# Last stage of a four-layer transformer kernel: centring matmul, gated feed-forward on GpSimd, scores tile by tile, end part reordered

**Profiler page.** The page is one execution under the profiler, slowest core; times in us unless marked ns, Lnnn a source line. Parts: engine busy times, 40 slices in busy tenths (PEclk is TensorE's granted clock), DMA queues, the critical chain, the costliest instruction groups (busy, mean ns, idle before and its releaser), DMA issues. The chain is left out here.

```text
span 718.9 us, 16168 instructions; the slowest of 8 cores (712.4 to 718.9 us)
## 1 busy us (share of the span) xinstructions
PE 573.9 (80%) x6656; PEld 348.4 (48%) x6656; DVE 501.4 (70%) x837; ACT 427.6 (59%) x777; POOL 106.3 (15%) x308
## 2 busy tenths in 40 slices
PE   4888889999888889999999734576586665688996
PEld 4446345655645444665644411344453433356675
DVE  5642777781473686783365489999999987897154
ACT  4353277685625357778536356678767767675443
POOL 6270015520121003400022000000000000000010
PEclk9999999999999999999999975799778768688999
DMA  8328400110083100100062130000000000000000
GB/s 238 125 74 158 138 2 25 30 43 17 1 150 112 46 2 25 50 24 3 1 112 28 58 136 0 1 1 1 1 1 2 1 0 1 2 2 1 2 0 8
DMA packets 15053, 29.15 MB, mean 41 GB/s; under 512 B 2431, under 2 KB 10628, under 8 KB 14340
## 3 DMA queue, kind: packets, MB, share of 16 engines
q1 hardware_dynamic: 14980, 28.12, 15.6%
HBM read 23.06 MB, written 5.05 MB: 39 GB/s over the span
## 5 line engine op out<-in xcount | busy, mean ns | idle before, releaser
L1846 DVE TENSOR_REDUCE mpart<-ring 128x1 f32<-128x400 f32 (+1 forms) x256 | 130.0, 566 | 29.1 <-PE ring L1574 28.0
L1754 ACT ACTIVATE prob<-x_ps 128x1024 f32<-128x1024 f32 (+1 forms) x112 | 102.8, 966 | 9.5 <-PE x_ps L1653 8.9
L2599 ACT ACTIVATE prob<-xa_ps 128x512 f32<-128x512 f32 (+2 forms) x107 | 61.6, 597 | 33.5 <-PE xa_ps L2227 24.1
L2223 PE MATMUL xa_ps<-neg_id,un 128*128 128x128 bf16 (+1 forms) x364 | 43.2, 253 | 39.1 <-ACT prob L2599 39.1
L2510 ACT ACTIVATE un<-s_sb 128x1601 fp8e4<-128x1601 f32 x31 | 47.7, 1540 | 43.1 <-DVE s_sb L2879 43.1
L1668 PE MATMUL av_ps<-prob,va 128*9 128x128 f32 (+1 forms) x1664 | 67.1, 276 | 0.4 <-ACT o_sb L1759 0.3
L1574 PE MATMUL ring<-k_st,q_st 64*128 64x400 bf16 (+1 forms) x256 | 59.1, 341 | 7.1 <-DVE mpart L1846 3.8
L2087 PE MATMUL ring<-k_st,q_st 128*128 128x400 bf16 (+1 forms) x128 | 43.4, 412 | 24.3 <-ACT s_sb L2520 19.3
L2870 DVE MAX8 mpart<-s_sb 128x8 f32<-128x1601 f32 x32 | 56.7, 1814 | 5.2 <-ACT s_sb L2520 5.2
L2520 ACT ACTIVATE s_sb<-ring 128x400 f32<-128x400 f32 (+1 forms) x128 | 58.8, 527 | 1.4 <-PE ring L2087 0.4
L2879 DVE MATCH_REPLACE8 s_sb<-m8b,s_sb 128x1601 f32<-128x1601 f32 x32 | 57.7, 1810 | 0.0
(11 more groups left out here) (446 smaller groups left out, 982.1 us busy)
## 6 DMA issues: line engine op xcount, KB each, us to landing
kc_dram<-k SPq DMA_DIRECT2D x36, 100.0 KB, 3.1
k_st<-kc_dram SPq DMA_DIRECT2D x4, 800.5 KB, 8.9
ctx_t<-in_ctxT SPq DMA_DIRECT2D x3, 800.5 KB, 4.2
w<-in_w SPq DMA_DIRECT2D x1, 2048.0 KB, 9.0
w<-in_w SPq DMA_DIRECT2D x1, 1856.0 KB, 20.1
w<-in_w SPq DMA_DIRECT2D x1, 1664.0 KB, 6.3
table<-in_rope SPq DMA_DIRECT2D x1, 1601.0 KB, 10.7
k_st<-kc_dram SPq DMA_DIRECT2D x4, 400.2 KB, 15.0
```

Source lines behind the costliest of these rows:

```text
L1754: nc.scalar.activation(prob[0:size, k % NPROB, :, 0:w], x_ps[0:size, 2 * (k % 2):2 * (k % 2) + 2, 0:w], ACT.Exp, scale=HEAD_SCALE).then_in ...
L1846: nc.vector.tensor_reduce(mpart[:, n % 4, 2 * hf + pl, c:c + 1], ring_ps[:, plan.at["s", n, i] % BANKS, 0:chunks[c][1]], AX.X, ALU.max).th ...
L2223: nc.tensor.matmul(x_ps[0:sizes[j], s % XBANKS, k * P:(k + 1) * P], un[:, n % 2, k, keys], p.neg_id[:], start=k == 0, stop=False, skip_gro ...
L2599: nc.scalar.activation(prob[0:size, s % NPROB, 0:w], x_ps[0:size, s % XBANKS, 0:w], ACT.Exp, scale=HEAD_SCALE).then_inc(g["exp"].sem, 1)
```

**Old kernel.**

| what | value |
|---|---|
| median of 3 runs | 722.37 us |
| the profiled execution's own time | 720.68 us |
| its span (slowest core) | 718.9 us |
| spans of the 8 cores | 712.4 to 718.9 us |
| busy in the span: PE / DVE / ACT / POOL | 573.9 / 501.4 / 427.6 / 106.3 us |
| from 575 to 628 us: PE / DVE / ACT / POOL busy | 32.51 / 42.26 / 35.88 / 2.10 us |
| from 628 to 664 us | 31.09 / 31.52 / 24.16 / 1.55 us |
| from 664 to 678 us | 13.34 / 0.52 / 8.38 / 0.00 us |
| from 678 us to the end | 32.99 / 19.64 / 15.06 / 3.58 us |

**Task.**

```python
# third layer, after its self-attention
h = _ln(x) * (1 + sc_mca) + sh_mca
q = (h @ w_q + b_q).reshape(B, L, H, D)
scores = jnp.einsum('bqhd,bkhd->bhqk', q, k) / jnp.sqrt(jnp.float32(D))
top_s, top_i = jax.lax.top_k(scores, TOPK)
attn = jax.nn.softmax(top_s, axis=-1)          # softmax of the 16 largest of 1601
o = ...                                        # attn times the gathered values
x = x + (o @ w_co + b_co) * g_mca
h = _ln(x) * (1 + sc_mlp) + sh_mlp
u = h @ w_m1 + b_m1
a, b = (u[..., :HID], u[..., HID:])            # HID = 512
x = x + (jax.nn.silu(a) * b @ w_m2 + b_m2) * g_mlp

# fourth layer: ln, attention over the context (one head of 128), router, experts, gate
nx = _layer_norm(x, ln_gamma, ln_beta)
weights = jax.nn.softmax((nx @ Wq) @ k3.T * 128 ** (-0.5))
combined = jnp.concatenate([nx, weights @ v3, anchor], axis=-1)
router_probs = jax.nn.softmax(combined @ router_W + router_b, axis=-1)
h = jax.nn.silu(einsum(combined, e_w1) + e_b1)                 # 3 experts
routed = jnp.sum((einsum(h, e_w2) + e_b2) * router_probs[..., None], axis=-2)
g = jax.nn.sigmoid(jax.nn.silu(combined @ gate_w1 + gate_b1) @ gate_w2 + gate_b2)
return x + g * (routed @ out_w + out_b)
```

**Patch.**

- Both norms: a constant matrix `centre` (identity minus the averaging matrix, built once on GpSimd) multiplies x, so TensorE gives x minus its mean directly. ScalarE squares it from PSUM and, in the steps, copies it to SBUF. The subtraction on VectorE is gone. In the steps the product with 1/std moves from VectorE to GpSimd.
- Gated feed-forward in the steps: all four blocks stand at one step, ScalarE adds the second half's bias, and GpSimd multiplies. ScalarE's tables are loaded 2 times in place of 4.
- Scores: the four chunks of one tile come one after another, where chunks of two tiles took turns. VectorE's first MAX8 of a pair waits for its own tile alone.
- The masks of the last two tiles are both made by VectorE (before: one by ScalarE, one by VectorE), and the last query placement (`mb`) is 3 steps earlier.
- End part: the first half's gate comes ahead of the second norm, table loads are moved, the biases of the experts' second product are added apart and earlier, the router's exponential comes before the gate's tanh with one table set for both, and the logits are read from PSUM.

```diff
+EXP_TANH = "exp_and_others"
...
-            self.put(self.sq, d0 + at + 1, m)
...
-            self.put(self.items, d0 + 6 + f // 2, ("m1a", f))
-            self.put(self.items, d0 + 6 + f // 2, ("m1b", f))
+            self.put(self.items, d0 + 6, ("m1a", f))
+            self.put(self.items, d0 + 6, ("m1b", f))
+            self.put(self.hidden, d0 + 6, f)
...
-        self.put(self.items, self.heads_from + 7, ("mb", NU - 1))
+        self.put(self.items, self.heads_from + 4, ("mb", NU - 1))
...
-    mark_at = {HEADS - 5: NU * HQ - 4, HEADS - 4: NU * HQ - 3, HEADS + 8: NU * HQ - 2}
+    mark_at = {HEADS - 5: NU * HQ - 4, HEADS - 4: NU * HQ - 3}
...
-            rest, hf = divmod(i, 2)
-            pl, c = divmod(rest, NCH)
+            tile, c = divmod(i, NCH)
+            pl, hf = divmod(tile, 2)
...
-            rest, hf = divmod(i, 2)
-            return n * HQ + rest // NCH * 2 + hf
+            return n * HQ + i // NCH
...
-                    pairs = [(p.const[:, C_MEAN, :], p.x[:, tokens(0)])]
+                    pe.wait_ge(g["zero"].sem, g["zero"].at(2))
+                    pairs = [(centre[:], p.x[:, tokens(0)])]
...
-                    pe.wait_ge(g["red"].sem, g["red"].at(nth["m1b", NF - 1]))
+                    pe.wait_ge(g["hid"].sem, g["hid"].at(NF))
...
                     if k % 2 == 0:
                         pe.wait_ge(g["rout"].sem, g["rout"].at(plan.nth["mb" if k else "m", n]))
-                    if k == 2:
-                        keep_warm(p, x_ps[:, s % XBANKS, :], 4)
-                    if k < G - 1:
+                    if k < 2:
                         pe.wait_ge(g["t16"].sem, g["t16"].at(n * HQ + k + 1))
                     else:
-                        pe.wait_ge(g["un_last"].sem, g["un_last"].at(1))
+                        pe.wait_ge(g["un_last"].sem, g["un_last"].at(k - 1))
...
-                nc.tensor.matmul(main[:, H:2 * H], p.const[:, C_MEAN, :], p.x[:, tokens(1)], start=True, stop=True).then_inc(t["mean"].sem, 1)
+                nc.tensor.matmul(main[:, H:2 * H], centre[:], p.x[:, tokens(1)], start=True, stop=True).then_inc(t["mean"].sem, 1)
...
-            def second(bank, c):
-
-                pe.wait_ge(x["sa"].sem, x["sa"].at(c + 1))
+            def second_bias(bank, c):
+
+                if c == 0:
+                    pe.wait_ge(x["sa"].sem, x["sa"].at(1))
                 at = V_OFF[3][0]["eb2"]
                 nc.tensor.matmul(bank[:, 0:E * H], p.const[:, C_ID, :], p.vec[:, 1, at:at + E, None].to_broadcast([P, E, H]), start=True, stop=False, skip_group_check=True)
+
+            def second(bank, c):
+
+                pe.wait_ge(x["sa"].sem, x["sa"].at(c + 1))
                 for e in range(E):
                     for m in range(2):
                         n = 2 * e + m
@@ -2421,23 +2427,23 @@
                 pe.wait_ge(t["hid"].sem, t["hid"].at(f + 1))
                 last = nc.tensor.matmul(main[:, 0:H], weight(p, layer, "m2", f), hid[:, f, :], start=f == 0, stop=f == NF - 1)
             last.then_inc(t["m2"].sem, 1)
+            gate2(xa_ps[:, 2, 3 * H:4 * H], 0)
             half(e_ps[:], "r", 0, 0, (1, 2))
             half(e_ps[:], "r", 0, 1, (0,))
             norm(1)
             half(e_ps[:], "r", 0, 1, (1, 2)).then_inc(x["r"].sem, 1)
             spread(1)
-            gate2(xa_ps[:, 2, 3 * H:4 * H], 0)
+            second_bias(x_ps[:, 0, :], 0)
             second(x_ps[:, 0, :], 0)
+            pe.wait_ge(x["th"].sem, x["th"].at(1))
+            offset(xa_ps[:, 2, :], A_AT, 4)
             pe.wait_ge(t["h"].sem, t["h"].at(2))
             nc.tensor.matmul(main[:, 3 * H:4 * H], w3["cq"], nx[:, tokens(1)], start=True, stop=True).then_inc(t["q3"].sem, 1)
-            pe.wait_ge(x["th"].sem, x["th"].at(1))
-            offset(xa_ps[:, 2, :], A_AT, 4)
-            half(xa_ps[:, 2, :], "a", 1, 0, (0,))
             pe.wait_ge(t["qb"].sem, t["qb"].at(1))
             for i in range(4):
                 c0, w = E_CHUNKS[i]
                 nc.tensor.matmul(ring_ps[:, i, 0:w], q_b[:], kt[:, c0:c0 + w], start=True, stop=True).then_inc(t["s3"].sem, 1)
-            half(xa_ps[:, 2, :], "a", 1, 0, (1, 2, 3))
+            half(xa_ps[:, 2, :], "a", 1, 0, (0, 1, 2, 3))
...
-                    pe.wait_ge(x["lg"].sem, x["lg"].at(1))
+                    pe.wait_ge(x["lgm"].sem, x["lgm"].at(1))
...
+            second_bias(ring_ps[:, 0, :], 1)
             pe.wait_ge(t["oq"].sem, t["oq"].at(1))
             nc.tensor.transpose(ring_ps[:, 3, H:2 * H], oq[:], p.const[:, C_ID, :]).then_inc(t["tf"].sem, 1)
             pe.wait_ge(t["o"].sem, t["o"].at(1))
             half(x_ps[:, 0, :], "b", 1, 1, (0, 1, 2)).then_inc(x["b"].sem, 1)
             half(xa_ps[:, 2, :], "a", 1, 1, (0, 1, 2, 3)).then_inc(x["a"].sem, 1)
             half(main, "r", 1, 1, (0, 1, 2)).then_inc(x["r"].sem, 1)
+            second(ring_ps[:, 0, :], 1)
             gate2(ring_ps[:, 1, 0:H], 1)
-            second(ring_ps[:, 0, :], 1)
...
                 if kind == "m1a":
-                    if i % 2 == 0:
+                    if i == 0:
                         nc.scalar.preload_act_table_set(SILU)
                     nc.scalar.activation(hid[:, i, :], src[:, 0:H], ACT.Silu, bias=vector(p, layer, "m1", i)).then_inc(g["rout"].sem, 1)
-                    if i % 2 == 1:
+                    if i == NF - 1:
                         nc.scalar.preload_act_table_set(LN_EXP)
+                    return
+                if kind == "mean":
+                    nc.scalar.activation(sqd[:], src[:, 0:H], ACT.Square).then_inc(g["sq"].sem, 1)
+                    nc.scalar.activation(xc[:], src[:, 0:H], ACT.Copy).then_inc(g["rout"].sem, 1)
+                    return
+                if kind == "m1b":
+                    nc.scalar.activation(hidb[:, i, :], src[:, 0:H], ACT.Identity, bias=vector(p, layer, "m1", NF + i)).then_inc(g["rout"].sem, 1)
                     return
                 if kind == "q3":
...
-                act.wait_ge(g["red"].sem, g["red"].at(nth["mean", m]))
-                nc.scalar.activation(sqd[:], xc[:], ACT.Square).then_inc(g["sq"].sem, 1)
...
+                act.wait_ge(t["mean"].sem, t["mean"].at(m + 1))
+                nc.scalar.activation(sqd[:], main[:, H:2 * H], ACT.Square).then_inc(t["sq"].sem, 1)
...
                 nc.scalar.activation(prob3[:, c0:c0 + w], ring_ps[:, i, 0:w], ACT.Exp, scale=SCALE3, bias=mx3[:, 1:2]).then_inc(t["p"].sem, 1)
-            nc.scalar.preload_act_table_set(SILU)
             for i in (1, 3):
                 k = len(key_tiles(i))
                 rows = sizes[4 * i + k - 1]
                 act.wait_ge(t["turn"].sem, t["turn"].at(i + 1))
                 nc.scalar.activation(pieces[i][0:rows, 0:k * P], ring_ps[0:rows, i, 0:k * P], ACT.Copy).then_inc(t["odd"].sem, 1)
+            nc.scalar.preload_act_table_set(SILU)
             act.wait_ge(t["tf"].sem, t["tf"].at(1))
             nc.scalar.activation(p.o_all[:, tokens(1)], ring_ps[:, 3, H:2 * H], ACT.Copy).then_inc(t["o"].sem, 1)
             expert_b(x_ps[:, 0, 0:3 * H], 1)
             expert_a(xa_ps[:, 2, :], 1)
+            nc.scalar.preload_act_table_set(EXP_TANH)
+            router(1)
             gate(ring_ps[:, 1, 0:H], 1)
-            nc.scalar.preload_act_table_set(LN_EXP)
-            router(1)

...
+            def norm_in(m):
+
+                pool.wait_ge(g["rstd"].sem, g["rstd"].at(m + 1))
+                nc.gpsimd.tensor_tensor(xc[:], xc[:], rstd[:], ALU.mult).then_inc(g["xn"].sem, 1)
...
+            nc.gpsimd.tensor_tensor(centre[:], p.const[:, C_ID, :], p.const[:, C_MEAN, :], ALU.subtract).then_inc(g["zero"].sem, 1)
...
+                for m in order.norm.get(k, []):
+                    norm_in(m)
+                for f in order.hidden.get(k, []):
+                    pool.wait_ge(g["rout"].sem, g["rout"].at(nth["m1b", f]))
+                    nc.gpsimd.tensor_tensor(hid[:, f, :], hid[:, f, :], hidb[:, f, :], ALU.mult).then_inc(g["hid"].sem, 1)
...
-                elif kind == "mean":
-                    ins = nc.vector.tensor_tensor(xc[:], p.x[:, tokens(0)], src[:, 0:H], ALU.subtract)
-                elif kind == "m1b":
-                    f = item[1]
-                    dve.wait_ge(g["rout"].sem, g["rout"].at(nth["m1a", f]))
-                    ins = nc.vector.scalar_tensor_tensor(hid[:, f, :], src[:, 0:H], vector(p, layer, "m1", NF + f), hid[:, f, :], ALU.add, ALU.mult)
...
-                dve.wait_ge(g["rstd"].sem, g["rstd"].at(m + 1))
-                nc.vector.tensor_tensor(xc[:], xc[:], rstd[:], ALU.mult).then_inc(g["xn"].sem, 1)
...
-                        dve.wait_ge(g["rout"].sem, g["rout"].at(nth["s", n, i - 1 + half]))
+                        dve.wait_ge(g["rout"].sem, g["rout"].at(nth["s", n, i - NCH * (1 - half)]))
...
-            q = NU * HQ - 1
             dve.wait_ge(g["x"].sem, g["x"].at((NU - 2) * NT))
-            dve.wait_ge(g["chain"].sem, g["chain"].at(8 * NPAIR))
```

(59 more changed lines are left out.)

**Effect.** Run time went down by 2.3%.

The changed kernel took 704.75 us (median of 4 runs, 704.08 to 707.13) against 722.38 us in the runs beside it: a ratio of 0.9769, 95% interval 0.975 to 0.9788, so 17.6 us faster.

The account below looks back on a forecast made before the run. The prediction took VectorE's top-k work as setting the pace until about 628 us, with ScalarE becoming the limit between masks. Terms 10.5 + 1.5 + 1 + 1.5 = 14.5 us took 722.4 to 707.9 us; it stated 707.5, range 701 to 715.

Parts of the forecast that it names:

- four terms: Gains of 10.5 us in the top-k work, 1.5 at the stage's start, 1 at the last masks, 1.5 in the end part.
- the 13 us that the prediction had first counted: Top-k work: four waits of 9.3 us, about 2.3 us of small operations and a 1.4 us wait for the mean, up to 13.
- VectorE's waits: Top-k work until about 628 us: root, SiLU and mean waits and small operations leave VectorE; 10.5 us counted as gained.
- ScalarE will not let all of that through: Between two masks in the top-k work: ScalarE's 3.66 us of slack goes, it becomes the limit; 10.5 of 13 us remain.
- The start: Start of the stage, VectorE waiting 5.2 us for scores: the first MAX8 needs four evictions, not eight; 1.5 us gained.
- The masks of the last tiles: After the last pair: the 1.53 us mask leaves ScalarE and idle VectorE makes it early; 1 us gained.
- The end part: Subtraction and late gate with its 1.28 us table load leave the second norm's path, expert work precedes the query; 1.5 us net.
- the tail, which was to give and take about equally: Reordered end of the end part: about equal gain and loss, since the early bias product stands before an awaited transpose.
- The strongest way to end slower: Eight feed-forward items at one step delay scores; two VectorE waits of 7 us give about 726 us; slower at all 0.04.

Follow-up runs that it names:

- all but the offload: The changed kernel with norms and gated feed-forward of the first half put back on VectorE, four table loads over two steps: 718.33 us, ratio 0.9938.

**Why the prediction was right.**

The direction and the range held, and each of its four terms had the right sign. One step failed, the one that made ScalarE the limit; it left the largest term 2.3 us too small, and a start and an end part put too high by 0.3 and 0.6 us made up for some of that, by chance. The sum of 14.5 us stands against 15.9 us in the stretches of the traces and 17.6 us in the measured time. With the 13 us that the prediction had first counted for this term its sum would have been 17 us, and the forecast 705.4 us. (The prediction's last line says 707.5 us where its sum gives 707.9 us.)

- **VectorE's waits, forecast at 10.5 us, measured at 12.8 us on average and 13.0 us on the slowest core: this is the main cause of the result.** VectorE was the pace-maker of the top-k attention, yet its list held the side work of the first 128 tokens, and it stood still until ScalarE had the root of a norm or a SiLU ready, four times, and once until TensorE had a mean: five waits of 10.7 us together on the slowest core, with about 2.3 us of small operations. With the norms and the gated product moved to TensorE, ScalarE and GpSimd, and nothing else changed, the kernel took 709.4 us in place of 722.3, 12.9 us less; with everything else changed and only this left out it took 718.33 us. In both kernels without the side work VectorE needs 229.7 to 229.9 us from its first MAX8 to its last MATCH_REPLACE8 on every core, without a wait of note; in both with it, 241.9 to 243.0 us.
- **The step that failed: "ScalarE will not let all of that through".** The prediction saw that the 3.66 us in which ScalarE idled before a mask would be used up, and they were: on the slowest core this mask came with no idle time, 3.09 us after its tile was ready, and the next one 5.85 us after. It then counted such lateness as lost time. But a mask only frees a buffer, which gets the scores of a tile that VectorE reached 13.0 us after the first of these masks began and 10.2 us after the second; it goes through the other two buffers meanwhile. In these traces a late mask cost nothing as long as the refill came before that. With two further table loads, 2.6 us more on ScalarE in that stretch, the two masks were 5.0 and 8.3 us late on the slowest core and VectorE never waited for scores; it waited 1.2 to 2.1 us for the output of the feed-forward itself. So ScalarE does have little to spare here, but through the side work's own chain, and the change stayed short of that edge.
- **The start, forecast at 1.5 us, measured at 1.2 us.** VectorE's wait for its first tile went from 5.28 to 4.07 us, and back to 5.24 us with the old order of the scores alone. The prediction counted eight copies before the first MAX8 of the old order; with chunks of two tiles in turns the first tile's last chunk is the seventh. Three copies fewer at 0.40 us each (twelve of them took 4.87 us) are the 1.2 us.
- **The masks of the last tiles, forecast at 1 us, measured at 1.16 us.** From the evidence attention's reciprocal to the last softmax's reciprocal it was 14.64 us on all cores before and 13.48 us on all cores after. That the masks alone did it is not shown. The change also drops four products that only kept TensorE busy there, which the prediction does not count. On TensorE of the kernel before, slowest core, they come first and the first product with the late mask second:

```profile
668.19 1.03 PE L167 MATMUL xa_ps<-place,id_bf 128*128 128x512 bf16 x4
669.05 0.39 PE L2247 MATMUL xa_ps<-neg_id,un 128*128 128x128 bf16 x4
```

ScalarE had the mask done at 667.01 + 1.53 = 668.54 us, and the product that needs it began 0.51 us later, behind the four. From the start of TensorE's product before them (selection of the heads' sums) to the masked product it was 2.30 us and is now 1.44 us; the other 0.3 us lie ahead of that, where the last query placement no longer stands. No run parts the three.
- **The end part, forecast at 1.5 us net, measured at 0.9 us.** From the reciprocal that opens it to the last sum it went from 38.02 to 37.13 us, on every core. The early gate worked: the second norm's output came 1.75 us earlier (15.54 us into the end part before, 13.79 after). Then the query's product waited behind the experts' second product and the bias blocks queued ahead of it, and 0.68 us of the lead were left when its copy began; the evidence part got it back to 1.40 us, and the bias product ahead of the transpose took 0.65 us, a cost that the prediction had named without a size. Before the router's exponential 0.34 us were won, and behind it 0.20 us lost, for a reason given below. So the tail, which was to give and take about equally, took 0.25 us (a lead of 1.14 us at the evidence scores' maxima, 0.89 us at the end), and the other 0.35 us are missing in what the early gate and the expert work ahead of the query come to together: 1.14 us where 1.5 us was forecast, with no price given for either alone.

The timeline of the changed kernel's end part, ScalarE, slowest core:

```profile
674.39 0.37 ACT L2666 ACTIVATE s_sb<-xa_ps,ls_hgb 128x128 f32<-128x128 f32 x1 [0.97 <-PE xa_ps L2380]
674.78 1.28 ACT L2682 ACT_TABLE_LOAD   x1
676.08 0.28 ACT L2647 ACTIVATE ls_sqd<-xa_ps 128x128 f32<-128x128 f32 x1
...
680.00 0.28 ACT L2685 ACTIVATE ls_q<-xa_ps 128x128 f32<-128x128 f32 x1 [2.35 <-PE xa_ps L2441]
```

The gate is now ahead of the table load, and the square of the second norm behind it; in the 2.35 us of the last row ScalarE waits for the query, and for 1.2 us of them the finished norm waits while TensorE is busy with expert work.

The strongest way to end slower, named as the eight feed-forward items at one step blocking TensorE and ScalarE together, did not come: TensorE waited 1.2 us there for ScalarE, and VectorE not at all. The 726 us given for it is not added up from rows; two waits of 7 us on top of the prediction's own 707.9 us would be 721.9 us.

**What to carry to other kernels.**

When one engine sets the pace, look in its list for operations that wait for a chain on other engines, not only for long ones: here 2.3 us of work carried 10.7 us of waits. Before counting a late release as lost time, ask when the buffer that it frees is needed; with two tiles in work and two in reserve, masks 3.1 and 5.9 us late were free. And what is moved off the pace-maker should not return through a later result that it must wait for: two table loads too many in that chain gave back 1.7 us on average, 0.5 us of it through a lower TensorE clock.

**What the runs showed of the hardware.**

**TensorE's clock made two kinds of cores.** The stretch from VectorE's last MATCH_REPLACE8 to the evidence attention's output held a wait of VectorE of 1.4 us on core 1 and 2.8 to 3.9 us on the seven others, in the same program. The windows of the changed kernel on core 0 and then core 1 (us, PE busy, PEld, DVE, ACT, POOL, PEclk, DMA share, GB/s), the same places counted from each core's mask:

```profile
629.60:633.60 4.00, 1.17 (x22) 0.67 (x22) 4.00 (x5) 3.93 (x7) 0.28 (x2) 0.98 0.00 0
633.60:638.60 5.00, 3.54 (x33) 2.13 (x34) 5.00 (x5) 3.52 (x6) 0.49 (x3) 0.50 0.00 0
638.60:643.60 5.00, 5.00 (x63) 4.12 (x62) 5.00 (x5) 3.15 (x6) 0.00 (x0) 0.83 0.00 0
```

```profile
630.30:634.30 4.00, 1.38 (x18) 0.87 (x22) 4.00 (x4) 3.97 (x7) 0.33 (x2) 0.77 0.00 0
634.30:639.30 5.00, 4.15 (x58) 2.65 (x50) 5.00 (x5) 4.26 (x7) 0.45 (x3) 0.84 0.00 0
639.30:644.30 5.00, 5.00 (x72) 4.00 (x72) 5.00 (x5) 3.23 (x7) 0.00 (x0) 1.00 0.01 3
```

In the first window TensorE was busy for only 1.2 to 1.4 of 4 us, while ScalarE did the evidence exponentials. On core 0 the granted clock was then 0.50 for 5 us, the lower of the two levels (1.2 GHz), and 0.83 after; on core 1 it had begun to fall earlier, and was 0.84 and 1.00. From the last MATCH_REPLACE8 to the last softmax's reciprocal core 0 took 18.56 us and core 1 16.68 us. Every kernel of this study has both kinds, and the cores of one execution differ by 2.1 to 3.0 us in this stretch, which no edit explains. On cores 0 and 2 of the kernel with four table loads the clock stayed at 1.00 throughout this stretch, and VectorE waited 1.4 us there. How many cores are of the quick kind differs too: one of eight in the changed kernel and five of eight in the one with all but the offload, so that the stretch has a mean of 18.47 us in the first and 17.45 us in the second. The Trainium skill, "TensorE: Matmul & The Clock Gate", Part 1, "What's actually happening", names two states of the gate, 1.2 and 2.4 GHz, and says that it is set by how busy TensorE has been recently. The trace agrees: the clock fell to 0.50 after TensorE's pause and rose again when TensorE was busy without a break.

**The clock also rose with the change.** The same window on core 7, first of the kernel before and then of the changed one (same columns), has a clock of 0.77 and 0.96:

```profile
590.00:628.00 38.00, 23.48 (x226) 14.25 (x226) 27.29 (x32) 26.40 (x49) 1.19 (x5) 0.77 0.01 1
```

```profile
590.00:628.00 38.00, 29.71 (x355) 19.10 (x353) 38.00 (x36) 33.97 (x69) 4.26 (x14) 0.96 0.01 2
```

TensorE was busy for 29.71 of the 38 us against 23.48 before; without VectorE's waits the changed kernel gets more of its work done in the window. That the faster clock helped ScalarE keep up is likely and was not tried.

**GpSimd slowed VectorE's two-input sums.** The timeline of the changed kernel, core 7, both engines:

```profile
696.42 0.45 POOL L2794 TENSOR_TENSOR s_sb<-s_sb 128x128 f32<-128x128 f32 x1
696.51 0.51 DVE L2979 TENSOR_TENSOR s_sb<-s_sb 128x128 f32<-128x128 f32 x1
696.96 0.45 POOL L2796 TENSOR_TENSOR s_sb<-s_sb 128x128 f32<-128x128 f32 x1
697.06 0.50 DVE L2981 TENSOR_TENSOR s_sb<-s_sb 128x128 f32<-128x128 f32 x1
```

Both sums of VectorE overlap one of GpSimd and take 0.51 and 0.50 us. Before, GpSimd was done at 713.99 + 0.45 = 714.44 us, and the second sum ran behind that:

```profile
713.99 0.45 POOL L2776 TENSOR_TENSOR s_sb<-s_sb 128x128 f32<-128x128 f32 x1
714.62 0.29 DVE L2978 TENSOR_TENSOR s_sb<-s_sb 128x128 f32<-128x128 f32 x1
```

It took 0.29 us. That is the 0.20 us lost at the end. The Trainium skill, "GPSIMD Engine Reference", section 8, says that the two engines share SBUF interfaces and contend where VectorE's instruction has two SBUF inputs. The trace agrees, and also in the reverse: while GpSimd multiplied during the top-k work, with one large input each, MAX8 stayed at 3.54 to 3.55 us for two.

**A table load cost what it shows.** In the changed kernel the load at 595.74 us took 1.28 us, and the first SiLU began at 597.04 us, 1.30 us after the load's start. The Trainium skill, "ScalarE: Activation LUTs", "What ACT_TABLE_LOAD costs", gives about 1.28 us for the load, which the trace confirms, and about 2.66 us with a drain for each switch; no such drain stands between the rows here, and the measurement decides.
